# Eight-core Mamba-plus-attention kernel: needed input-projection columns first, the first parts copied inside SBUF, no separate constants block

## The chip, the cores and the metric

One Trainium2 chip, eight cores, no exchange between them. Two cores share each of the four sequences; both compute the recurrent layer for the whole sequence and the attention for half of its rows. The metric is the device time of the slowest core in microseconds (us).

## The reference, cut to what matters

x is 4 x 1024 x 512. A layernorm, then a Mamba block with an MLP behind it, then attention. The change touches the front of the Mamba block:

```python
zxbcdt = u @ in_proj_w.T                       # u: normalised twice, 1024 x 512; 1408 columns out
z, x, Bc, Cc, dt_raw = jnp.split(zxbcdt, splits, axis=-1)   # 512, 128, 128, 512, 128
dt = jax.nn.softplus(dt_raw @ dt_proj_w.T + dt_proj_b)      # 512 channels
def step(h, inp):
    x_t, dt_t, B_t, C_t = inp
    dA = jnp.exp(dt_t[..., None] * A)
    h = dA * h + (dt_t * x_t)[..., None] * B_t[:, :, None, :]
    y = jnp.einsum('bgpn,bgn->bgp', h, C_t)
```

Each of 512 channels has 32 states, so 16384 recurrences run over 1024 steps. All matmuls are done as three products of rounded heads and tails, so every operand is split: the head is a rounded copy (ScalarE), the tail is the value less the head (VectorE).

## The kernel before, in words

`build` makes the identity and loads a small `own` selector in a block of its own (L2187 to L2198), and then runs `stage12`, `stage3`, `stage4` and `stage5`. Only `build` and `stage12` change; the `own` selector is read first in `stage4`.

`stage12` works on two halves of 512 tokens. A **tile** is 128 of the 16384 recurrences (4 channels x 32 states) over the 512 tokens of a half: 128 tiles a half, 256 in all, in groups of 32 (one `it`). For a tile, TensorE spreads the dt values and the dt times x values of its channels over 128 partitions (`spread_dt` L889, `spread_dtx` L903, from the buffer `both_in`), ScalarE makes exp (L586), VectorE multiplies by B (L705) and scans (L722), GpSimd multiplies by C (L432), TensorE sums over the states (L911).

What `both_in` holds for 32 tiles is four **parts** of softplus(dt): head and tail of dt, head and tail of dt times x, each 128 channels x 512 tokens. They are made in `parts` by `part_heads` (ScalarE, L508, L509) and `part_tails` (VectorE, L693, L694). A tile w reads slot r = w % 4 of `both_in`, so the first four tiles touch all four slots.

The start, in program order on each queue:

- SP (all DMAs are issued by it): x rows of the first half (L301), five small constants (L302 to L306), four pieces of `in_w` with all 1408 columns (L308), `dt_w` (L309); then the waits: x channels to memory (`store_x`), x repeated over the four groups of 32 partitions (`repeat_x`, L249), B and C0 to memory (L257), the parts to memory (`store_parts`, L263), and `load(0)`: parts (L285), B (L290), C and x (L293, L294) back in the layout of the tiles, after a wait for the stores.
- VectorE: layernorm statistics of the first half, `normalise` (L667), then for each of the five weight pieces its tail (L797), after the first four also a tail of u (`tail_u`, L673); the tail of dt_raw (L679), softplus steps, `part_tails`.
- ScalarE: two roots, then for each piece a wait, its head (L567) and after the first four a head of u (`head_u`, L462); it waits once for all five constants. Then the spread matrix (L571), the exp table, `negA`; then what TensorE has ready: dt_raw, x, dt0, B, C0 (`bring`), the softplus steps.
- TensorE: turns u (`turn`, L857), waits for all five weight tails (L960), then the products of `OUTS[:5]` = dt_raw, x, dt0, B, C0 (L36 to L38; twelve matmuls each, dt0 three), then tile 0.

The other outputs (C1 to C3, z, dt1 to dt3, and all of the second half) are made between the tiles, at tile numbers written out in `CHUNK_AT` and `AT`; the softplus steps of those lie on GpSimd. The softplus steps count on one semaphore, `soft`, 13 a use. Loads of the later groups (`load(1)` and so on) stand in SP's order by hand and wait for the parts stored.

In the code, `ROWS` says which 128 columns of `in_w` belong to which output.

## Time and profile before

| | |
|---|---|
| runs | 1049.21, 1049.78, 1052.93 us; median 1049.78 |
| profiled execution | 1052.35 us |
| span of its slowest core (core 1) | 1050.6 us; the other cores 1031.8 to 1041.5 |
| busy on core 1 | TensorE 837.1, VectorE 758.4, GpSimd 616.5, ScalarE 467.6 us |
| mean granted TensorE clock | core 1 0.800, the others 0.805 to 0.820 |

All trace times are those of core 1 unless another is named, in us from the first instruction. A timeline row has start, length, engine, line, operation, output and inputs, count, and in brackets how long the engine had been idle and what ended it. SPq rows are DMA issues. PEclk is the granted clock of TensorE, 1.00 being the higher of its two levels, 2.4 GHz, and 0.50 being 1.2 GHz. The row of a stretch has its length, then busy time and count of TensorE, its weight loads, VectorE, ScalarE and GpSimd, then PEclk, the DMA share and GB/s.

### The profile page before, as it was taken

The page shows a single profiled execution, that of the slowest core. Times are in us where ns is not written, and L with a number is a line of the kernel's source. Part 1 is how long each engine was busy: PE and PEld are TensorE (multiplying, and loading weights), DVE is VectorE, ACT ScalarE, POOL GpSimd, SP SyncE. Part 2 cuts the span into 40 slices and gives each one's busy share as a digit, 9 for nine tenths or more (in the row PEclk, how much of TensorE's full clock was granted, in tenths as well). Part 3 has the DMA queues.
Part 4 walks back from the last instruction along what each step waited for, and adds up shares of the span by engine and source line. Part 5 has one row for each costly group of instructions (what it writes and reads, how often), then busy time and mean ns, then how long its engine had stood idle before and what let it go on. Part 6 is the DMA issues. An engine that isn't in the chain of part 4 may idle for free. (4 is left out here: it accounts for less than half of the span.)

```text
span 1050.6 us, 10404 instructions; the slowest of 8 cores (1031.8 to 1050.6 us)
## 1 busy us (share of the span) xinstructions
PE 837.1 (80%) x3420; PEld 459.1 (44%) x3420; DVE 758.4 (72%) x923; ACT 467.6 (45%) x750; POOL 616.5 (59%) x429
## 2 busy tenths in 40 slices
PE   1569979988887758878888848978788995497798
PEld 1434324334322213333433426867677883254455
DVE  5269999899999989996999916265644514457754
ACT  4344754554653453564766623332342210243252
POOL 3037768768877877896999934223231935046353
PEclk9858857669855557856999968989999997679599
DMA  6352534172062440502310058214340437915001
GB/s 171 121 121 69 132 99 114 38 167 84 31 150 80 103 136 32 150 21 61 90 41 31 0 181 250 61 61 130 111 130 1 150 136 202 222 38 155 21 1 41
DMA packets 75013, 103.34 MB, mean 98 GB/s; under 512 B 7120, under 2 KB 34000, under 8 KB 74960
## 3 DMA queue, kind: packets, MB, share of 16 engines
q1 hardware_dynamic: 74960, 102.68, 35.6%
q8 instruction: 27, 0.44, 0.2%
q14 instruction: 26, 0.21, 0.1%
HBM read 72.18 MB, written 28.31 MB: 96 GB/s over the span
## 5 line engine op out<-in xcount | busy, mean ns | idle before, releaser
L432 POOL TENSOR_TENSOR s_hc<-s_h,s_C_in 128x512 f32<-128x512 f32 x256 | 334.4, 1325 | 140.1 <-DVE s_h L722 60.6
L586 ACT ACTIVATE s_dt_ps<-s_dt_ps,s_negA 128x512 f32<-128x512 f32 x256 | 168.0, 661 | 175.7 <-PE s_dt_ps L889 174.6
L903 PE MATMUL s_dtx_ps<-s_both_in,s_spread 64*128 64x512 f32 x256 | 147.2, 609 | 82.7 <-DVE s_dtxB L705 62.9
L889 PE MATMUL s_dt_ps<-s_both_in,s_spread 64*128 64x512 f32 x256 | 162.5, 636 | 18.2 <-DVE s_h L722 18.2
L705 DVE TENSOR_TENSOR s_dtxB<-s_dtx_ps,s_B_in 128x512 f32<-128x512 f32 x224 | 150.2, 671 | 37.0 <-PE s_dtx_ps L903 36.7
L722 DVE TENSOR_TENSOR_SCAN s_h<-s_dt_ps,s_carry,s_dtxB 128x512 f32<-128x512 f32 x128 | 161.1, 1270 | 8.4 <-issue 8.4
L722 DVE TENSOR_TENSOR_SCAN s_h<-s_dt_ps,s_dtxB 128x512 f32<-128x512 f32 x128 | 154.9, 1210 | 0.6 <-DVE s_dtxB L705 0.6
L903 PEld LDWEIGHTS s_dtx_ps<-s_both_in,s_spread 64*128 64x128 f32 x256 | 55.9, 235 | 182.7 <-DVE s_dtxB L705 113.7
L1289 POOL TENSOR_TENSOR s_w_tail<-s_raw,s_w_head 128x1536 fp32r<-128x1536 f32 (+1 forms) x20 | 58.6, 2937 | 125.9 <-ACT s_w_head L1178 106.8
L911 PE MATMUL s_y_ps<-s_hc,s_gather 128*32 128x512 f32 x512 | 97.9, 849 | 2.5 <-POOL s_hc L432 2.5
L1936 POOL TENSOR_TENSOR s_row_sum<-s_row_sum,s_prob 128x1536 f32<-128x1536 f32 (+1 forms) x12 | 46.4, 3869 | 79.7 <-PE s_y_ps L2107 67.3
L889 PEld LDWEIGHTS s_dt_ps<-s_both_in,s_spread 64*128 64x128 f32 x256 | 59.0, 231 | 74.8 <-DVE s_h L722 66.2
L36 PE MATMUL s_o_ps<-x_head,in_w_head 128*128 128x512 f32 x136 | 76.5, 562 | 6.6 <-DVE s_dt_w_tail L797 3.8
L1991 DVE TENSOR_REDUCE s_mx<-s_s_ps 128x1 f32<-128x512 f32 (+1 forms) x80 | 45.7, 595 | 33.1 <-PE s_s_ps L2071 27.4
L37 PE MATMUL s_o_ps<-x_tail,in_w_head 128*128 128x512 f32 x136 | 61.8, 454 | 0.0
L38 PE MATMUL s_o_ps<-x_head,in_w_tail 128*128 128x512 f32 x136 | 61.2, 450 | 0.0
L36 PEld LDWEIGHTS s_o_ps<-x_head,in_w_head 128*128 128x128 f32 x136 | 29.1, 214 | 68.3 <-issue 59.5
L36 PE MATMUL s_gu_ps<-x_head,s_w_head 128*128 128x512 f32 x112 | 46.8, 418 | 12.4 <-ACT s_gate_up_squares L1255 9.1
L2091 PE MATMUL s_e_ps<-s_q_stack,s_k_stack 98*128 98x512 f32 (+3 forms) x128 | 47.6, 435 | 10.1 <-DMA s_q_stack<-s_nm_t 10.1
L2068 PE MATMUL s_s_ps<-s_k_stack,s_q_stack 96*128 96x512 f32 (+1 forms) x80 | 41.5, 552 | 15.9 <-DMA s_k_stack<-k_s 12.3
L403 POOL TENSOR_TENSOR s_dtxB<-s_x_repeated,s_B_in 128x512 f32<-128x512 f32 x32 | 41.2, 1286 | 22.0 <-PE s_y_ps L911 14.5
L36 PE MATMUL s_acc_ps<-s_w_head,in_w_head 128*128 128x512 f32 x88 | 36.3, 413 | 13.9 <-POOL s_w_tail L1289 13.2
(327 smaller groups left out, 1611.2 us busy)
## 6 DMA issues: line engine op xcount, KB each, us to landing
both_s<-s_parts SPq DMA_DIRECT2D x32, 256.0 KB, 2.6
s_both_in<-both_s SPq DMA_DIRECT2D x32, 256.0 KB, 5.8
s_C_in<-C_s SPq DMA_DIRECT2D x32, 256.0 KB, 7.3
s_k_stack<-k_s SPq DMA_DIRECT2D x9, 512.0 KB, 13.4
k_s<-s_k_out SPq DMA_DIRECT2D x8, 512.0 KB, 2.8
s_raw<-down_w SPq DMA_DIRECT2D x15, 256.0 KB, 4.1
s_raw<-gate_w SPq DMA_DIRECT2D x14, 256.0 KB, 3.1
s_raw<-up_w SPq DMA_DIRECT2D x14, 256.0 KB, 3.5
```

Of the source, the lines that this page charges most:

```text
L36: nc.tensor.matmul(out, w_head, x_head, start=first, stop=False)
L37: nc.tensor.matmul(out, w_head, x_tail, start=False, stop=False)
L38: return nc.tensor.matmul(out, w_tail, x_head, start=False, stop=last)
L432: nc.gpsimd.tensor_tensor(hc[:, w % 8], h[:, w % 8], C_in[:, it % 2, v % 4], ALU.mult).then_inc(multiplied, 1)
L586: nc.scalar.activation(decay(w), decay(w), ACT.Exp, scale=negA[:, i:i + 1]).then_inc(exp_done, 1)
L705: nc.vector.tensor_tensor(dtxB[:, w % BRING], dtx_ps[:, POSITION[w] % 2], B_in[:, it % 2], ALU.mult).then_inc(b_done, 1)
L722: nc.vector.tensor_tensor_scan(h[:, w % 8], decay(w), dtxB[:, w % BRING], start, ALU.mult, ALU.add).then_inc(scanned, 1)
L889: nc.tensor.matmul(decay(w), spread[0:64, q], both_in[0:64, u, r, :], start=True, stop=True).then_inc(dt_ready, 1)
L903: nc.tensor.matmul(dtx_ps[:, n % 2], spread[64:P, q], both_in[64:P, u, r, :], start=True, stop=True).then_inc(dtx_ready, 1)
L911: last = nc.tensor.matmul(y_ps[STATE * r:STATE * (r + 1), :], gather[:, q], hc[:, (GROUP * g + r) % 8], start=q == 0, stop=q == TILES // G ...
L1289: nc.gpsimd.tensor_tensor(tail, source, head.bitcast(F32), ALU.subtract).then_inc(w_ready, 1)
L2091: nc.tensor.matmul(e_ps[:, hh, cols], k_st[0:QK + 2, it, hh, P * blk:P * (blk + 1)], q_st[0:QK + 2, it, hh, first_query(blk):OWN], start=T ...
```

## The change

- The columns of `in_w` are put in another order on the host, so that dt_raw, x, B and C0 are columns 0 to 511 (`FIRST`). The four pieces are loaded and split in two: those 512 columns first, then, behind the constants and `dt_w`, the other 896. TensorE waits for each first piece as it uses it, for `dt_w` at dt0, and for all nine at C1.
- The block of its own goes: the identity is made at the head of GpSimd's part of `stage12`, `own` is loaded behind the weights.
- For the first 32 tiles, x and B go from SBUF to SBUF (x_in, B_in), C0 still by memory, and the parts go from `parts` to `both_in` in 16 copies of 64 KB, four for each slot r, with a semaphore for each slot; TensorE waits at tiles 0 to 3 for the slot that the tile uses.
- `part_heads` and `part_tails` release head and tail of log and of the product with x one by one; a use counts 14 on `soft`.

```diff
     EARLY = 5
-    ROWS = {"dt_raw": 10, "x": 4, "B": 5} | {f"C{m}": 6 + m for m in range(4)} | {f"z{m}": m for m in range(4)}
+    ROWS = {"dt_raw": 0, "x": 1, "B": 2} | {f"C{m}": 3 + m for m in range(4)} | {f"z{m}": 7 + m for m in range(4)}
+    FIRST = 4 * P
...
-    NORM_STEPS, SOFT_STEPS = 15, 13
+    NORM_STEPS, SOFT_STEPS = 15, 14
...
         w_loaded = [sem(f"w_loaded{n}") for n in range(NC + 1)]
-        const_loaded, x_loaded = sem("const_loaded"), sem("x_loaded")
+        const_loaded, x_loaded, rest_loaded = sem("const_loaded"), sem("x_loaded"), sem("rest_loaded")
+        first_parts = [sem(f"first_parts{r}") for r in range(REP)]
...
-        weights = [(w_raw[c], w_head[:, c, :], w_tail[:, c, :], norm1[:, c:c + 1]) for c in range(NC)]
+        def in_columns(c, cols):
+            return w_raw[c][:, cols], w_head[:, c, cols], w_tail[:, c, cols], norm1[:, c:c + 1]
+
+        weights = [in_columns(c, slice(0, FIRST)) for c in range(NC)]
         weights.append((dtw_raw, dtw_head[:, :], dtw_tail[:, :], 1.0))
+        rest = [in_columns(c, slice(FIRST, FF)) for c in range(NC)]
+        ALL_W = len(weights) + len(rest)
+        to_load = lambda it: 16 * (4 + DMAS * (it // 2)) if it % 2 == 0 else 16 * DMAS * (it // 2 + 1)
...
                         sp.wait_ge(y_out, it - 1)
-                    else:
-                        sp.wait_ge(A_ready, 1)
-                    sp.wait_ge(parts_stored, 64 * (it + 1))
+                    sp.wait_ge(parts_stored, 64 * it)
...
                 sp.dma_start(norm1[:, :], d["norm1"]).then_inc(const_loaded, 16)
+                for c in range(NC):
+                    sp.dma_start(w_raw[c][:, 0:FIRST], d["in_w"][P * c:P * (c + 1), 0:FIRST]).then_inc(w_loaded[c], 16)
...
                 sp.dma_start(norm2[:, :], d["norm2_blocks"]).then_inc(const_loaded, 16)
+                sp.dma_start(dtw_raw, d["dt_w"]).then_inc(w_loaded[NC], 16)
                 for c in range(NC):
-                    sp.dma_start(w_raw[c], d["in_w"][P * c:P * (c + 1), :]).then_inc(w_loaded[c], 16)
-                sp.dma_start(dtw_raw, d["dt_w"]).then_inc(w_loaded[NC], 16)
+                    sp.dma_start(w_raw[c][:, FIRST:FF], d["in_w"][P * c:P * (c + 1), FIRST:FF]).then_inc(rest_loaded, 16)
+                sp.dma_start(persist["own"][:, :], d["own"]).then_inc(persist["own_loaded"], 16)
...
+                first = slice(0, STATE)
...
                 repeat_x(0, 0)
+                for n in range(4):
+                    sp.dma_start(x_in[STATE * n:STATE * (n + 1), 0], x_ch[first, :]).then_inc(cx_loaded[0], 16)
+                sp.wait_ge(o_free[bank(0, "B")], freed(0, "B"))
+                for n in range(4):
+                    sp.dma_start(B_in[STATE * n:STATE * (n + 1), 0], staged[first, STAGED.index("B"), :]).then_inc(loaded[0], 16)
+                store(0, "C0")
+                store(0, "B")
+                sp.wait_ge(A_ready, 1)
+                staged_all(0, "C0")
+                for n in range(4):
+                    sp.dma_start(C_in[STATE * n:STATE * (n + 1), 0],
+                                 d["C_s"][0, :, 0:TT].rearrange("(r n) t -> n r t", n=STATE)).then_inc(cx_loaded[0], 16)
+                sp.wait_ge(soft, SOFT_STEPS)
+                for r in range(REP):
+                    for n in range(4):
+                        sp.dma_start(both_in[STATE * n:STATE * (n + 1), 0, r].bitcast(F32),
+                                     parts[STATE * r:STATE * (r + 1), n, :]).then_inc(first_parts[r], 16)
                 repeat_x(0, 1)
-                store(0, "B")
-                store(0, "C0")
-                store_parts(0, 0)
-                load(0)
...
                     sp.wait_ge(y_stored[u], 32)
-                sp.wait_ge(parts_stored, 64 * ITS)
+                sp.wait_ge(parts_stored, 64 * (ITS - 1))
...
                 sp.wait_ge(h_stored, 16)
+                sp.wait_ge(persist["own_loaded"], 16)
...
                     it, n = w // TILES, by_pool(w)
-                    pool.wait_ge(loaded[it % 2], 16 * DMAS * (it // 2 + 1))
+                    pool.wait_ge(loaded[it % 2], to_load(it))
...
+                nc.gpsimd.memset(ident[:, :], 0.0).then_inc(persist["ident_ready"], 1)
+                pool.wait_ge(persist["ident_ready"], 1)
+                nc.gpsimd.affine_select(out=ident[:, :], in_=ident[:, :], compare_op=ALU.not_equal, fill=1.0, base=0,
+                                        pattern=[[-1, P]], channel_multiplier=1).then_inc(persist["ident_ready"], 1)
...
                             act.wait_ge(x_stored, 16 * t)
+                            act.wait_ge(cx_loaded[0], 16 * CX_DMAS)
...
                         n = len(STAGED) * t + STAGED.index(name)
+                        if n == 4:
+                            act.wait_ge(loaded[0], 64)
...
                     n = NC * t + m
-                    act.wait_ge(soft, SOFT_STEPS * n + 11)
-                    if n:
-                        act.wait_ge(parts_stored, 64 * n)
-                    nc.scalar.activation(parts[:, 0, :].bitcast(F32R), log_w, ACT.Copy)
+                    act.wait_ge(soft, SOFT_STEPS * n + 10)
+                    if n > 1:
+                        act.wait_ge(parts_stored, 64 * (n - 1))
+                    elif n:
+                        for r in range(REP):
+                            act.wait_ge(first_parts[r], 64)
+                    nc.scalar.activation(parts[:, 0, :].bitcast(F32R), log_w, ACT.Copy).then_inc(soft, 1)
+                    act.wait_ge(soft, SOFT_STEPS * n + 12)
...
                         head_u(0, n)
+                act.wait_ge(rest_loaded, 64)
+                for raw, head, _, scale in rest:
+                    nc.scalar.activation(head, raw, ACT.Copy, scale=scale).then_inc(w_head_done, 1)
...
                     nc.vector.tensor_tensor(parts[:, 1, :].bitcast(F32R), log_w, parts[:, 0, :], ALU.subtract)
+                    dve.wait_ge(soft, SOFT_STEPS * (NC * t + m) + 13)
...
                     if v == 0:
-                        dve.wait_ge(loaded[it % 2], 16 * DMAS * (it // 2 + 1))
+                        dve.wait_ge(loaded[it % 2], to_load(it))
...
                     normalise(0, s)
-                for n, (raw, head, tail, scale) in enumerate(weights):
+                for n, (raw, head, tail, scale) in enumerate(weights + rest):
...
                         pe.wait_ge(o_free[n % 2], n // 2)
+                    if t == 0 and c == 0 and name == "C1":
+                        pe.wait_ge(w_ready, ALL_W)
...
                     if w == first_of[it]:
-                        pe.wait_ge(loaded[u], 16 * DMAS * (it // 2 + 1))
+                        pe.wait_ge(loaded[u], to_load(it))
+                    if w < REP:
+                        pe.wait_ge(first_parts[w], 64)
...
                     turn(0, s)
-                pe.wait_ge(w_ready, NC + 1)
...
                     for c in range(chunks(name)):
+                        if name == "dt_raw":
+                            pe.wait_ge(w_ready, c + 1)
+                        if name == "dt0":
+                            pe.wait_ge(w_ready, len(weights))
...
         ident_ready = ctx.enter_context(nc.semaphore("ident_ready"))
-        persist = dict(own=own, ident=ident, mean_all=mean_all, rstd_all=rstd_all, ident_ready=ident_ready)
-        with nc.Block() as block:
-            @block.sync
-            def _(sp):
-                sp.dma_start(own[:, :], d["own"]).then_inc(own_loaded, 16)
-                sp.wait_ge(own_loaded, 16)
-
-            @block.gpsimd
-            def _(pool):
-                nc.gpsimd.memset(ident[:, :], 0.0).then_inc(ident_ready, 1)
-                pool.wait_ge(ident_ready, 1)
-                nc.gpsimd.affine_select(out=ident[:, :], in_=ident[:, :], compare_op=ALU.not_equal, fill=1.0, base=0,
-                                        pattern=[[-1, P]], channel_multiplier=1).then_inc(ident_ready, 1)
+        persist = dict(own=own, own_loaded=own_loaded, ident=ident, mean_all=mean_all, rstd_all=rstd_all, ident_ready=ident_ready)
...
+    in_w = np.asarray(L0_attn_in_proj_w).T
+    in_order = np.concatenate([np.arange(P * m, P * (m + 1)) for m in (10, 4, 5, 6, 7, 8, 9, 0, 1, 2, 3)])
     arrays = {
-        "in_w": transposed(L0_attn_in_proj_w), "dt_w": transposed(L0_attn_dt_proj_w),
+        "in_w": np.ascontiguousarray(in_w[:, in_order]), "dt_w": transposed(L0_attn_dt_proj_w),
```

## Rows read from the trace of the kernel before

**Rows 1.** Timeline of TensorE, the first row after 41 us.
```profile
60.79 0.76 PE L903 MATMUL s_dtx_ps<-s_both_in,s_spread 64*128 64x512 f32 x1 [19.44 <-DMA s_B_in<-B_s]
```

**Rows 2.** Timeline of all engines, 0 to 27 us.
```profile
0.81 0.38 SPq L2190 DMA_DIRECT2D own_selector<-own  x1
...
3.05 0.38 SPq L301 DMA_DIRECT2D s_x_rows<-x  x1
...
9.06 0.51 SPq L309 DMA_DIRECT2D s_dtxB<-dt_w  x1
...
14.51 1.46 ACT L567 ACTIVATE in_w_head<-s_hc,s_norm 128x1408 fp32r<-128x1408 f32 x1
...
16.88 1.68 DVE L797 SCALAR_TENSOR_TENSOR in_w_tail<-s_hc,s_norm,in_w_head 128x1408 fp32r<-128x1408 f32 x1
...
19.31 1.08 PE L857 MATMUL s_o_ps<-ident,s_x_rows 128*128 128x128 f32 x4 [1.62 <-DVE x_tail L673]
...
23.11 0.62 ACT L567 ACTIVATE s_dt_w_head<-s_dtxB 128x512 fp32r<-128x512 f32 x1
...
26.34 0.31 ACT L574 ACTIVATE s_negA<-s_negA 128x128 f32<-128x128 f32 x1
26.39 0.29 PEld L36 LDWEIGHTS s_o_ps<-x_head,in_w_head 128*128 128x128 f32 x1 [4.21 <-DVE s_dt_w_tail L797]
```

**Rows 3.** DMA issues, 0 to 62 us: KB each, median us from issue to landing.
```profile
s_x_rows<-x SPq DMA_DIRECT2D x2, 1024.0 KB, 7.0
...
s_x_repeated<-s_x_channels SPq DMA_DIRECT2D x12, 64.0 KB, 2.0
s_dtxB<-dt_w SPq DMA_DIRECT2D x1, 256.0 KB, 11.8
...
C_s<-s_staged SPq DMA_DIRECT2D x1, 256.0 KB, 2.2
```

**Rows 4.** Timelines of ScalarE, VectorE and TensorE, 31 to 48 us.
```profile
31.92 0.60 ACT L470 ACTIVATE s_dt_raw_head<-s_o_ps 128x512 fp32r<-128x512 f32 x1 [5.27 <-PE s_o_ps L38]
...
32.55 0.69 DVE L679 TENSOR_TENSOR s_dt_raw_tail<-s_o_ps,s_dt_raw_head 128x512 fp32r<-128x512 f32 x1 [6.21 <-ACT s_dt_raw_head L470]
...
34.76 0.40 PE L36 MATMUL s_o_ps<-s_dt_raw_head,s_dt_w_head 128*128 128x512 f32 x1
...
44.21 0.69 DVE L229 TENSOR_TENSOR s_softplus<-s_softplus,s_x_repeated 128x512 f32<-128x512 f32 x1
...
46.72 0.68 DVE L694 TENSOR_TENSOR s_parts<-s_softplus,s_parts 128x512 fp32r<-128x512 f32 x1
```

**Rows 5.** Timeline of SP's queue, 35 to 54 us.
```profile
35.95 4.93 SPq L249 DMA_DIRECT2D s_x_repeated<-s_x_channels  x8
42.51 0.33 SPq L257 DMA_DIRECT2D B_s<-s_staged  x1
...
51.57 1.74 SPq L285 DMA_DIRECT2D s_both_in<-both_s  x4
```

**Rows 6.** Landing of the four both_in loads issued at 51.57 to 52.9 us.
```profile
DMA to landing us min/median/max: 4.3/5.5/6.5
```

**Rows 7.** Timeline of TensorE, 64 to 68 us: tiles 3 and 4.
```profile
64.70 0.79 PE L903 MATMUL s_dtx_ps<-s_both_in,s_spread 64*128 64x512 f32 x1
...
67.00 0.79 PE L903 MATMUL s_dtx_ps<-s_both_in,s_spread 64*128 64x512 f32 x1
```

**Rows 8.** Timeline of VectorE, 86 to 90 us.
```profile
87.22 1.21 DVE L722 TENSOR_TENSOR_SCAN s_h<-s_dt_ps,s_dtxB 128x512 f32<-128x512 f32 x1
...
88.93 1.21 DVE L722 TENSOR_TENSOR_SCAN s_h<-s_dt_ps,s_dtxB 128x512 f32<-128x512 f32 x1
```

**Rows 9.** Waits of VectorE, 60.5 to 130 us: total us, times, longest us.
```profile
DVE s_dtxB L705 <- PE s_dtx_ps L903: 17.3, 6, 14.2
```

**Rows 10.** Stretch 70 to 80 us on core 1, then on core 5.
```profile
70.00:80.00 10.00, 10.00 (x24) 5.14 (x23) 9.04 (x12) 8.08 (x13) 7.86 (x7) 0.50 0.07 26
...
70.00:80.00 10.00, 9.50 (x37) 4.31 (x35) 10.00 (x13) 6.96 (x12) 8.91 (x8) 1.00 0.14 52
```

## The prediction

> **What bounds the kernel now.** The profiled execution took 1052.35 us, the span of its slowest core is 1050.6 us, so 1.75 us lie around the span. No core waits for another here, so the time is that of one core's chain. I read TensorE's timeline first, at the one long hole that the slices of the page show at its start [rows 1]: it stands still for 19.4 us before its first tile, at 60.79, and what ends the wait is the load of B_in. Nothing of the tile loop can start before that, so this is the place where the change acts: the reader should see a start of 60.8 us that is one chain and not a busy engine. Then the timeline of that chain, engine by engine [rows 2, 4, 5, 7], and the landing times of its transfers [rows 3, 6].
>
> The chain is: x is loaded only after the small block of its own for the own selector and the identity, at 3.05 us instead of 0.81; the rows are normalised and turned; VectorE alternates the tails of five weight pieces with four tails of u; TensorE starts the products at 26.39, when the last weight tail is done (its row names that tail as releaser) [rows 2]. dt_raw, x and dt0 follow, then the softplus steps to the parts, ready at 46.72+0.68 = 47.4 [rows 4]. Then 13.4 us pass with no engine at work: parts to memory, parts and B back [rows 5], first tile at 60.79 [rows 1].
>
> Once the loop runs, VectorE has hardly a gap: of its 17.3 us of waits between 60.5 and 130 us, 14.2 are the remainder of the start [rows 9]. So a tile costs the same work wherever it begins, and what the start saves is carried to the end unless a wait inside the loop takes it.
>
> **The change, part by part.**
>
> 1. No block of its own. The x load moves from 3.05 to 0.81: **2.24 us** [rows 2]. GpSimd's two identity steps now stand ahead of its mask steps; it has nothing else to do before the first scan, and TensorE's first turn needs a normalised row anyway, so x's statistics hide this. The load of own moves behind all weights; it is used in a later stage and costs one issue there.
>
> 2. Needed columns first. The head of a 1408-column piece takes 1.46 us, its tail 1.68; 512 columns take 0.62 (the dt_w head) and 0.69 (the dt_raw tail) [rows 2, 4]. VectorE now needs, from its first weight tail on (16.88 before, 14.64 now), four weight tails and four tails of u, some 0.66 each when they follow one another: 5.3 us, to 20.0. The turns keep up: a turn of 1.1, a head of 0.6 and a tail of 0.69 make 2.4 us for every second piece, against 2.6 of VectorE's own work. TensorE no longer waits for the dt_w tail. So products start at 20.0 instead of 26.39: **6.4 us**, the 2.24 of part 1 among them.
>
> The rest of the columns (896, by the two durations above about 0.98 us a head and 1.1 a tail) is not gone. On ScalarE it is 3.9 us ahead of the 3.0 us of spread, table load and negA (from 23.11+0.62 to 26.65) [rows 2]. Before, ScalarE then stood idle 5.3 us until dt_raw came at 31.92 [rows 4]. Now: dt_w head done at 19.7, rest to 23.6, spread and negA to 26.6, while dt_raw is ready at 31.92-6.4 = 25.5. Its head is 1.1 us late, but dt0 began 34.76-33.24 = 1.5 us after the dt_raw tail, because x's twelve matmuls lay between. So this costs nothing as long as the rest lands by about 20.1. The last weight piece landed 11.8 us after its issue at 9.1, at 20.9 [rows 3] with the same bytes in all; 2.24 earlier is 18.6, and behind an extra set of four transfers I take 19.5. x landed at 10.05, the 3.1 MB behind it by 20.9: 3.5 us for 1 MB, while x itself took 7.0 less the 2.0 of any copy, 5 us [rows 3]. If the cut pieces all move as x did, the rest lands at 7.8+3.1*5 = 23.4 and 3.3 us are lost; the constants, now behind the first pieces and needed by the first head, would be late with it. I take no loss, since the bytes and the number of big copies are nearly the same, and keep 3.3 for the range.
>
> 3. The parts' heads are split in two with separate releases: the log head and log tail now lie beside the multiply by x. The chain from 44.21 was multiply 0.69, two heads 1.2, two tails 1.3, to 47.4; now multiply, one head, one tail: **1.1 us**, parts at 47.4-6.4-1.1 = 39.9. In the seven later uses these steps are off the path.
>
> 4. SBUF to SBUF. What SP does now has to be counted as a queue. B's staged copy ends at 42.45 on the old clock (its store starts at 42.51) [rows 5], 36.05 on the new. From there: four B_in copies from SBUF. The eight x repeats of the same shape cost 4.93 us, 0.62 each [rows 5], so 2.4 us; C0's store, and its landing after 2.2 us [rows 3]; four C_in loads at the 0.45 of both_in's: 1.8. SP comes to the wait for the parts at 36.05+2.4+2.2+1.8 = **42.5**, 2.6 us after they are ready: SP is late next, so the 1.1 us of step 3 are worth nothing by themselves. Then 16 copies of 64 KB, 0.6 each. The first four are issued by 44.9, but stand behind 1 MB of C_in: the both_in loads of the same size landed 4.3 to 6.5 us after their own issue, the last 7.85 us after the first issue [rows 5, 6], 1.2 us for 256 KB. That puts C_in at 40.65+7.85 = 48.5 and four copies of 64 KB behind it, a quarter of 1.2 each, at 49.7. **Tile 0 at 49.9 instead of 60.79.** The 16th copy is issued at 42.5+15*0.6 = 51.5 and lands 2.1 later (repeats: 2.0 [rows 3]): 53.6. TensorE reaches tile 3 at 49.9+3.9 = 53.8 by its old pace (60.79 to 64.70 [rows 1, 7]). So tile 3 starts at 53.8 instead of 64.70: **10.9 us earlier**, and later tiles use parts already there.
>
> The rows show that 64 KB take 0.6 us of SP, where a 256 KB both_in load takes 0.44 [rows 5], so a byte costs SP five times as much. The Trainium skill has a rule that speaks against this step (DMA: Bandwidth & Descriptors, Rules for kernel authors): coalesce small transfers, under 64 KB it is mostly overhead. The trace agrees on the issue cost. Worked out from the rows: if the cost of all 16 copies lay ahead of tile 0, it would start at 53.7, tile 3 at 57.6, a gain of 7.1 instead of 10.9. A tile waits only for its own four here, so I take 10.9 and keep the other as a rival.
>
> 5. What else moves. The second x repeat is issued after the 16 copies, at 52.1 to 54.5; its user is at tile 11, 20 us later. x_in, B and C0 waits ahead of reuse (third C, second x) are met long before. Load of tiles 32 on waits only for the second parts as before, tile for tile.
>
> **Sum.** 6.4 (products) + 4.5 (from parts to tile 3: 64.70-47.4 = 17.3 before, 53.8-41.0 = 12.8 now, with 41.0 the old parts time less 6.4) = 10.9 us. Against the profiled execution 1052.35-10.9 = 1041.45; the median of the three runs, 1049.78, lies 2.57 below the profiled one, so I expect a median of 1038.9, said as **1039**.
>
> **The rivals.**
>
> A, data late: the cut pieces move at x's pace, the rest lands at 23.4, dt_raw's head and with it B's copy are 3.3 us late. Gain 7.6: 1042.2. For it: x's own pace; against: x was the first copy of all, and what came behind it was faster.
>
> B, SP or the queue hands the copies out slower: at 1.0 us a copy instead of 0.6 tile 3 starts at 59.6 and the gain is 5.1: 1044.7, no change that can be told (about 0.5%, 5.2 us, is what a measurement tells). For it: two SBUF sides of 32 partitions each; against: eight like copies landed 2.0 us after issue each [rows 3].
>
> C, the gain is given back inside the loop by some 6 to 10 us, through the second half's turn or the loads of later tiles: 1045 to 1049, taken as 1046. Against it: VectorE's waits [rows 9], which leave no stall in the loop that an earlier start could lengthen.
>
> D, slower: TensorE at its low clock. After its idle stretch core 1 still had a granted clock of 0.50 (1.2 of 2.4 GHz) from 70 to 80 us [rows 10], and a tile took 2.30 us (64.70 to 67.00 [rows 7]), against 1.71 a few tiles later (87.22 to 88.93 [rows 8]); core 5, as idle before, had 1.00 from 70 to 80 [rows 10]. Fed by single copies, TensorE starts with pauses again. If that keeps the low clock for more tiles of the first pass, each costs 0.59: 19 more tiles eat the 10.9 us, and 30 (those from the fourth to the turn of the second half) would give 1057. It decides at 19. For it: core 1's eight or more slow tiles; against: how the first four tiles are fed says nothing on the tiles after the fourth, which come as before. TensorE: Matmul & The Clock Gate (its Part 1) in the Trainium skill says that activity is what releases the clock; on core 5 the trace agrees, on core 1 it had not come 19 us after the first tile.
>
> E, more: the slowest core loses its slow tiles as well (core 5 did not have them), another 3 to 5 us: 1035.
>
> F, the small copies are paid ahead of the loop after all, by the skill's rule on coalescing: gain 7.1, 1042.7. Against: the wait of each tile is for its own four.
>
> That the change does not do what it says would be a loop start that moves by the 2.24 us of the block alone: 1047.5; it is in C's chance.
>
> **How the numbers follow.** Forecast 0.56 (its own range 1035 to 1043), A 0.14, F 0.05, E 0.06, B 0.07, C 0.07, D 0.05. Faster by over 0.5% means below 1044.5: forecast, A, F and E, 0.81. Within: B and C, 0.14. Slower: D, 0.05. The range leaves out D and the outer parts of C and B and takes in the term bounds and the scatter of the slowest core: 1032 to 1046.
>
> **What would show each step.** x load at 0.8 and products at 20 (steps 1, 2); ScalarE's dt_raw head within 1.5 us of the product; SP issuing parts at 42.5, not waiting for them; tile 0 near 50 and tile 3 near 54; tile 32 and the end of the stage both some 11 us earlier on each core. I am wrong if tile 3 is not before 58, or if the lead at tile 3 is not there at the end of the stage.

## Result and profile after

The changed kernel took 1037.64 us (median of 1037.71, 1035.36, 1052.08 and 1037.58), the kernel before 1049.49 (1047.15 to 1052.93). Most of these kernels have a slow execution now and then, with the cores of one die at a lower granted clock, as the one of 1052.08 here; the medians count these executions, the ratios and gains leave them out, and two profiles below, of "no block only" and of "VectorE late", are of such executions. The ratio is 0.9877, 95% interval [0.984, 0.9915]: faster by 9 to 17 us. Timed again in another session it took 1038.42, ratio 0.989 [0.9858, 0.9921]. The profiled execution took 1037.71 us; its slowest core, core 7, has a span of 1035.8, the others 1021.3 to 1032.1.

The same places as in the rows of before, now on core 7. First SP's queue, with start, length, line, what it moves and count:

```profile
0.81 0.42 SPq L307 DMA_DIRECT2D s_x_rows<-x  x1
...
1.81 1.47 SPq L310 DMA_DIRECT2D s_hc<-in_w  x2
...
33.56 2.44 SPq L327 DMA_DIRECT2D s_x_in<-s_x_channels  x4
37.61 2.36 SPq L330 DMA_DIRECT2D s_B_in<-s_staged  x4
40.01 0.57 SPq L265 DMA_DIRECT2D C_s<-s_staged  x1
40.63 0.46 SPq L265 DMA_DIRECT2D B_s<-s_staged  x1
42.63 1.74 SPq L336 DMA_DIRECT2D s_C_in<-C_s  x4
44.41 10.04 SPq L341 DMA_DIRECT2D s_both_in<-s_parts  x16
```

x is issued at 0.81 (3.05 before [rows 2]). The 16 copies take 10.04 us to issue, 0.63 each, and start 1.8 us behind the first C_in load. When they land is in the DMA issues of 0 to 62 us (KB each, median us from issue to landing):

```profile
s_x_rows<-x SPq DMA_DIRECT2D x2, 1024.0 KB, 7.7
s_C_in<-C_s SPq DMA_DIRECT2D x4, 256.0 KB, 7.3
s_both_in<-s_parts SPq DMA_DIRECT2D x16, 64.0 KB, 5.2
...
s_x_repeated<-s_x_channels SPq DMA_DIRECT2D x12, 64.0 KB, 2.0
```

64 KB from SBUF to SBUF land after 2.0 us as repeats and as x_in or B_in copies, but after 5.2 (median) as both_in copies: these are issued behind C_in. Now ScalarE, VectorE and TensorE on the way to the parts:

```profile
20.52 0.62 ACT L602 ACTIVATE s_dt_w_head<-s_dtxB 128x512 fp32r<-128x512 f32 x1
21.04 1.96 ACT L607 ACTIVATE in_w_head<-s_hc,s_norm 128x896 fp32r<-128x896 f32 x2
22.90 1.96 ACT L607 ACTIVATE in_w_head<-s_h,s_norm 128x896 fp32r<-128x896 f32 x2
...
27.46 0.31 ACT L612 ACTIVATE s_negA<-s_negA 128x128 f32<-128x128 f32 x1
27.68 0.58 ACT L498 ACTIVATE s_dt_raw_head<-s_o_ps 128x512 fp32r<-128x512 f32 x1
```

```profile
9.35 2.47 DVE L669 BATCH_NORM_STATS2 s_stats<-s_x_rows 128x6 f32<-128x512 f32 x4 [9.35 <-DMA s_x_rows<-x]
...
39.31 0.69 DVE L237 TENSOR_TENSOR s_softplus<-s_softplus,s_x_repeated 128x512 f32<-128x512 f32 x1
40.03 0.69 DVE L731 TENSOR_TENSOR s_parts<-s_softplus,s_parts 128x512 fp32r<-128x512 f32 x1
40.69 0.69 DVE L733 TENSOR_TENSOR s_parts<-s_softplus,s_parts 128x512 fp32r<-128x512 f32 x1
```

```profile
21.50 0.76 PE L36 MATMUL s_o_ps<-x_head,in_w_head 128*128 128x512 f32 x1 [1.51 <-DVE x_tail L711]
...
53.56 0.76 PE L946 MATMUL s_dtx_ps<-s_both_in,s_spread 64*128 64x512 f32 x1 [17.13 <-DMA s_both_in<-s_parts]
...
54.60 0.79 PE L946 MATMUL s_dtx_ps<-s_both_in,s_spread 64*128 64x512 f32 x1 [0.25 <-DMA s_both_in<-s_parts]
...
55.70 0.79 PE L946 MATMUL s_dtx_ps<-s_both_in,s_spread 64*128 64x512 f32 x1 [0.31 <-DMA s_both_in<-s_parts]
...
58.00 0.79 PE L946 MATMUL s_dtx_ps<-s_both_in,s_spread 64*128 64x512 f32 x1
```

The reader should see three things. The products start at 21.50 instead of 26.39 [rows 2], behind an x that landed 8.5 us after its issue on this core. The second heads of the weights (896 columns) lie in front of dt_raw's head without a gap and find their data there. And the hole in front of tile 0 is hardly shorter than before, 17.13 us against 19.44 [rows 1], and ends with a both_in copy; from parts ready (41.4) to tile 3 (58.0) it is 16.6 us against 17.3 before.

Cores differ by 1 to 3 us at each of these points, so the experiments are read by means over the eight cores. "Lead at tile 3" is how much earlier the scan of tile 3 starts in the profiled execution than in the one of before (67.1 us there), and "gain" is how much lower the mean time of the eight cores, over all executions compared, is than that of the kernel before in the same session, with its standard error. The changed kernel: lead 6.6 and, in the second session, 8.1; gain 10.8±0.7.

### The profile page after: what moved, and what is told of

Read it like the earlier page. It is cut to its first block and busy times, and to the rows that moved or that the text cites. A ratio compares the mean times of both kernels' runs of the same rounds, so it can differ in the third digit from the quotient of the medians.

```text
span 1035.8 us, 10415 instructions; the slowest of 8 cores (1021.3 to 1035.8 us)
## 1 busy us (share of the span) xinstructions
PE 828.3 (80%) x3420; PEld 456.8 (44%) x3420; DVE 760.2 (73%) x927; ACT 468.1 (45%) x754; POOL 617.3 (60%) x429
## 5 line engine op out<-in xcount | busy, mean ns | idle before, releaser
L946 PE MATMUL s_dtx_ps<-s_both_in,s_spread 64*128 64x512 f32 x256 | 144.1, 596 | 79.0 <-DVE s_dtxB L744 60.9
L930 PE MATMUL s_dt_ps<-s_both_in,s_spread 64*128 64x512 f32 x256 | 160.0, 625 | 19.2 <-DVE s_h L761 19.2
L954 PE MATMUL s_y_ps<-s_hc,s_gather 128*32 128x512 f32 x512 | 95.5, 829 | 1.7 <-POOL s_hc L460 1.7
L36 PE MATMUL s_o_ps<-x_head,in_w_head 128*128 128x512 f32 x136 | 71.9, 529 | 4.3 <-DVE x_tail L814 2.8
L37 PE MATMUL s_o_ps<-x_tail,in_w_head 128*128 128x512 f32 x136 | 58.3, 428 | 0.0
L38 PE MATMUL s_o_ps<-x_head,in_w_tail 128*128 128x512 f32 x136 | 57.6, 424 | 0.0
L36 PE MATMUL s_gu_ps<-x_head,s_w_head 128*128 128x512 f32 x112 | 47.0, 419 | 12.2 <-ACT s_gate_up_squares L1301 9.0
```

Of the source, the lines that this page charges most:

```text
L36: nc.tensor.matmul(out, w_head, x_head, start=first, stop=False)
L37: nc.tensor.matmul(out, w_head, x_tail, start=False, stop=False)
L930: nc.tensor.matmul(decay(w), spread[0:64, q], both_in[0:64, u, r, :], start=True, stop=True).then_inc(dt_ready, 1)
L946: nc.tensor.matmul(dtx_ps[:, n % 2], spread[64:P, q], both_in[64:P, u, r, :], start=True, stop=True).then_inc(dtx_ready, 1)
L954: last = nc.tensor.matmul(y_ps[STATE * r:STATE * (r + 1), :], gather[:, q], hc[:, (GROUP * g + r) % 8], start=q == 0, stop=q == TILES // G ...
```

## Experiments

| kernel | products start | tile 3 | lead | gain | ratio |
|---|---|---|---|---|---|
| before | 25.8 | 67.1 | | | 1 |
| changed (two profiles) | 20.9, 20.0 | 60.5, 59.0 | 6.6, 8.1 | 10.8±0.7 | 0.989 [0.9858, 0.9921] |
| no block only | 24.1 | 65.8 | 1.3 | 1.7±1.0 | 0.9978 [0.9948, 1.0008] |
| columns only | 22.0 | 63.6 | 3.5 | 4.9±0.9 | 0.9943 [0.9915, 0.9971] |
| split heads only | 26.0 | 66.0 | 1.1 | 1.2±1.1 | 1.0006 [0.9976, 1.0036] |
| changed, by memory | 20.1 | 60.6 | 6.5 | 8.2±0.8 | 0.9949 [0.9922, 0.9976] |
| changed, heads together | 19.9 | 59.2 | 7.9 | 10.4±1.0 | 0.9912 [0.988, 0.9945] |
| changed, C_in last | 20.0 | 54.6 | 12.5 | 10.5±1.1 | 0.9901 [0.9867, 0.9935] |
| changed, C_in by ScalarE | 20.2 | 58.5 | 8.6 | 10.8±0.8 | 0.9902 [0.9863, 0.9941] |
| changed, C_in between | 20.2 | 60.1 | 7.0 | 8.2±1.4 | 0.993 [0.9894, 0.9966] |
| changed, constants first | 19.7 | 58.7 | 8.4 | 8.3±1.7 | 0.9919 [0.989, 0.9949] |
| changed, GpSimd late | 20.2 | 59.3 | 7.8 | 11.6±1.3 | 0.9909 [0.9879, 0.994] |
| changed, VectorE late | 20.4 | 62.7 | 4.4 | 6.8±1.0 | 0.9955 [0.9924, 0.9985] |

### The parts of the change, one at a time

Heads and tails of the parts released together again:

```diff
-    NORM_STEPS, SOFT_STEPS = 15, 14
+    NORM_STEPS, SOFT_STEPS = 15, 13
...
-                    act.wait_ge(soft, SOFT_STEPS * n + 10)
+                    act.wait_ge(soft, SOFT_STEPS * n + 11)
...
-                    nc.scalar.activation(parts[:, 0, :].bitcast(F32R), log_w, ACT.Copy).then_inc(soft, 1)
-                    act.wait_ge(soft, SOFT_STEPS * n + 12)
+                    nc.scalar.activation(parts[:, 0, :].bitcast(F32R), log_w, ACT.Copy)
...
-                    dve.wait_ge(soft, SOFT_STEPS * (NC * t + m) + 13)
```

> The change, with the two heads and the two tails of the parts released together as before. The change gave some 12 us, but the first tiles moved by only 6.5 us (mean over the cores), so 3 to 5 us came from inside or behind the tile loop. Theory S (the split does it: in each later use ScalarE no longer stands still for GpSimd's product with the exps of the next tiles queued behind): the first tile moves by less than 0.3 us against the change, since SP is late anyway, and the time is 2.5 to 4 us above the change's, some 1040 to 1042. Theory L (luck of the clock, and the start): within 1 us of the change's 1037.6, and ScalarE's wait for GpSimd's product is back at 10 us at no cost.

The time did not change (1039.62, gain 10.4 against 10.8). The same edit alone on the kernel before:

> The kernel before, with only the split release of the parts' heads and tails. Theory S: 1.1 us at the first tile, and 2.5 to 4 us more through the loop: 3.5 to 5 us faster than before. Theory L: 1.1 us faster, which this measurement can hardly tell from nothing.

Tile 3 is 1.1 us earlier, as worked out, and the gain of 1.2±1.1 is too small to be told from none. Step 4 undone, the rest of the change kept (parts, x and B by memory, as before):

```diff
-                for n in range(4):
-                    sp.dma_start(x_in[STATE * n:STATE * (n + 1), 0], x_ch[first, :]).then_inc(cx_loaded[0], 16)
...
-                        sp.dma_start(both_in[STATE * n:STATE * (n + 1), 0, r].bitcast(F32),
-                                     parts[STATE * r:STATE * (r + 1), n, :]).then_inc(first_parts[r], 16)
...
+                store_parts(0, 0)
+                load(0)
```

> The change, with the first 32 tiles' x, B and parts by memory as before (no copies inside SBUF). The start then has the parts at 41.4 and tile 0 about 13.4 us later, at 54.8, tile 3 at 58.7. By my sum in the prediction the copies were worth 4.5 us less what SP lost; by the trace of the change they are worth only 0.7 us at tile 3 (58.0), because they stand behind C_in. So: time 0.5 to 1.5 us above the change's. If the prediction's 4.5 us hold in some other way: 3 to 5 us above.

Its median is 1043.02. From the start of the products to tile 3 it needs 40.5 us, the changed kernel 39.6 and 39.0: so the copies bring about 1.2 us at tile 3. In time they bring 2.6±1.1 (10.8 less 8.2), which lies between the two values expected. Then the other two, each put alone on the kernel before; the changed kernel was timed beside them again:

> The kernel before, without the block of its own (the identity at the head of GpSimd's part, own loaded behind the weights). Prediction's step 1: x is issued at 0.8 and lands 2.24 us earlier, at 7.85, since the constants follow it as before, and tile 0 and the end come 2.2 us earlier: mean over the cores 1035.8. In the change x landed at 9.35; if that was the pieces of weights right behind x, it lands here at 7.9; if it was the earlier start itself, at 9.3 here too and the gain is 0.7 us.

> The kernel before, with only the needed columns loaded and split first (block kept, parts by memory, heads together). Prediction's step 2 alone: products 4.2 us earlier (26.39 to 22.2) if x lands as before at 10.1; with x 1.5 us late behind the pieces of weights, as the change showed it, 2.7 to 3 us earlier. Mean over the cores 1034 to 1035.5.

> The change itself again, beside its relatives on one chip, since the slowest core scatters by some 5 us and the mean over the cores of one run by some 2. All theories: mean over the cores near 1026.5 to 1027.5, against 1038.0 before. If the copies inside SBUF are worth what the first tiles show (0.1 us at tile 3 against the kernel with the first parts by memory), it is within 1.5 us of that kernel's 1029.8; if they are worth 3 us or more by another way, it stays at 1026.4.

The block's end moves the products by 1.7 us, the columns move them by 3.8, and the gains are 1.7±1.0 and 4.9±0.9. 1.7, 4.9 and 1.2 add to 7.8±1.7, and all three together, the kernel by memory, gave 8.2±0.8: the parts add up, as far as these errors can tell.

### Why the copies bring so little at tile 3

C_in's four loads moved behind the 16 copies:

```diff
-                sp.wait_ge(A_ready, 1)
-                staged_all(0, "C0")
-                for n in range(4):
-                    sp.dma_start(C_in[STATE * n:STATE * (n + 1), 0],
...
                 sp.wait_ge(soft, SOFT_STEPS)
                 for r in range(REP):
                     for n in range(4):
...
+                sp.wait_ge(A_ready, 1)
+                staged_all(0, "C0")
+                for n in range(4):
+                    sp.dma_start(C_in[STATE * n:STATE * (n + 1), 0],
```

> The change, with the four C_in loads (1 MB) issued behind the 16 copies of the parts instead of ahead of them. Theory Q (the copies stand behind C_in in the DMA queues): SP reaches the copies at about 41.4 instead of 44.4, the fourth lands 2.0 to 2.6 us after its issue instead of 7, tile 0 starts at 46 instead of 53.6, tile 3 at 53.5 instead of 58.0, GpSimd's first product waits for C_in to some 60 and catches up, and the time falls by 3 to 5 us below the change's 1037.6. Rival (copies with both sides on 32 partitions are slow by themselves): landing stays above 4 us, tile 3 gains at most the 3 us of the earlier issue. Second rival: GpSimd, late by some 10 us, holds the scans from tile 8 on, and nothing is gained.

TensorE's timeline on core 7, and its DMA issues from 30 to 62 us:

```profile
42.20 0.76 PE L946 MATMUL s_dtx_ps<-s_both_in,s_spread 64*128 64x512 f32 x1 [9.06 <-DMA s_both_in<-s_parts]
44.59 0.79 PE L946 MATMUL s_dtx_ps<-s_both_in,s_spread 64*128 64x512 f32 x1 [1.59 <-DMA s_both_in<-s_parts]
47.05 0.79 PE L946 MATMUL s_dtx_ps<-s_both_in,s_spread 64*128 64x512 f32 x1 [1.67 <-DMA s_both_in<-s_parts]
49.55 0.79 PE L946 MATMUL s_dtx_ps<-s_both_in,s_spread 64*128 64x512 f32 x1
```

```profile
s_both_in<-s_parts SPq DMA_DIRECT2D x16, 64.0 KB, 2.0
s_C_in<-C_s SPq DMA_DIRECT2D x4, 256.0 KB, 4.8
```

With nothing ahead of them the copies land in 2.0 us, and the tiles start every 2.4 us, as fast as four copies of 0.6 us can be issued. Tile 3 is 4.4 to 5.9 us earlier than in the changed kernel. On core 7 the first copy is issued at 38.28, as soon as the parts are ready (38.25), where the changed kernel's SP came 3.0 us after them. So what held the changed kernel's tiles was the 1 MB of C_in ahead of the copies, by its own issue and by its transfer, not the number of the copies.

But the end did not move (median 1037.54, gain 10.5). What took the lead back stands in the timelines of VectorE and GpSimd on core 7, to 90 us:

```profile
78.33 5.05 DVE L731 TENSOR_TENSOR s_parts<-s_softplus,s_parts 128x512 fp32r<-128x512 f32 x1
83.30 0.68 DVE L733 TENSOR_TENSOR s_parts<-s_softplus,s_parts 128x512 fp32r<-128x512 f32 x1
```

```profile
56.35 9.17 POOL L460 TENSOR_TENSOR s_hc<-s_h,s_C_in 128x512 f32<-128x512 f32 x7 [46.80 <-DMA s_C_in<-C_s]
...
77.87 4.95 POOL L460 TENSOR_TENSOR s_hc<-s_h,s_C_in 128x512 f32<-128x512 f32 x4
```

GpSimd waited for C_in until 56.35, then ran seven products back to back, and had no gap until 82.82. VectorE reaches the second parts' tail at 78.33, just as GpSimd runs four products back to back, and this tail, 0.68 us long by itself, takes 5.05 us and ends 0.5 us after that run. Here is the same place in the changed kernel (core 7):

```profile
87.11 0.92 DVE L731 TENSOR_TENSOR s_parts<-s_softplus,s_parts 128x512 fp32r<-128x512 f32 x1
87.96 1.77 DVE L733 TENSOR_TENSOR s_parts<-s_softplus,s_parts 128x512 fp32r<-128x512 f32 x1
```

```profile
83.73 5.44 POOL L460 TENSOR_TENSOR s_hc<-s_h,s_C_in 128x512 f32<-128x512 f32 x4
```

Both tails together take 5.7 us in one and 2.6 in the other, and the first tail takes 3.67 to 5.43 us on seven of the eight cores of the kernel with C_in last. The eighth, core 2, comes to it 3.3 us after GpSimd's run began, as core 7 of the changed kernel does:

```profile
82.54 0.94 DVE L731 TENSOR_TENSOR s_parts<-s_softplus,s_parts 128x512 fp32r<-128x512 f32 x1
```

```profile
79.20 5.41 POOL L460 TENSOR_TENSOR s_hc<-s_h,s_C_in 128x512 f32<-128x512 f32 x4
```

From the scan of tile 15 to that of tile 17, between which the tails lie, core 2 takes 7.2 us, the other seven 8.8 to 12.2 (mean of all eight 10.2), the cores of the changed kernel 7.0 to 7.3. On cores 0 and 3 1.5 us of it is VectorE's wait for GpSimd's last softplus step. So 3 us of the extra lead are lost at this place; by tile 34 the mean scan starts 2.1 us earlier than in the changed kernel's first profile and 0.4 earlier than in its second. That the tail waited for GpSimd is read from these times; no run took GpSimd's products away to prove it. It is 3 of the 4 us by which the mean way from tile 3 to tile 34 is longer here (74.0 us against 70.2 and 69.9). The fourth is lost before tile 15, most of it on cores 2 and 6; why is not shown.

C_in loaded from ScalarE's queue instead, so that SP's copies do not stand behind it:

```diff
-                sp.wait_ge(A_ready, 1)
-                staged_all(0, "C0")
-                for n in range(4):
-                    sp.dma_start(C_in[STATE * n:STATE * (n + 1), 0],
...
                 part_heads(0, 0)
+                slot0 = STAGED.index("C0")
+                act.wait_ge(staged_stored[slot0], 16)
+                for n in range(4):
+                    act.dma_start(C_in[STATE * n:STATE * (n + 1), 0],
```

> The change, with the four C_in loads issued by ScalarE, which is idle between the last head of the parts and tile 0, instead of by SP ahead of the 16 copies. With C_in last, tile 3 came 5.9 us earlier but only 2.1 us were left at tile 34, where VectorE stood 5 us in the parts' tails of tile 16 because GpSimd, 9 us late through C_in, was behind with the softplus steps. Theory Q+G (copies behind C_in, and GpSimd's start both count): SP issues the copies at 41.4, tile 0 at 46 to 48, tile 3 at 52 to 54, GpSimd's first product directly behind scan 0, tile 34 some 4 to 5 us earlier than with the change, time 3 to 5 us below it (mean over the cores 1022 to 1024). Rival (the DMA engines are shared, so the 1 MB of C_in holds the copies whichever queue issues it): first copies land at 49 or later, tile 3 no earlier than 56, gain below 2 us.

Its timeline on core 7 shows the issues at 41.69 beside SP's copies from 40.45 on, and the landings:

```profile
41.69 1.87 ACTq L618 DMA_DIRECT2D s_C_in<-C_s  x4
```

```profile
DMA to landing us min/median/max: 2.0/5.3/6.9
```

The very first copies land in 2.0 to 2.2 us, the fourth already not before 47.62, and the later ones take up to 6.9: another queue did not keep C_in from slowing them. Tile 0 starts at 47.76 on this core, but tile 1 only at 51.67 and tile 3 at 55.08, and the gain is the changed kernel's (10.8±0.8). The theory was right on tile 0, the rival on the rest. The Trainium skill (DMA: Bandwidth & Descriptors, Queues, rings and completion order) says that an engine's completion signal lands only after every earlier write of that DMA engine, those of other queues too. The trace agrees with that, but plain sharing of the engines would look the same.

C_in between the copies of slots 1 and 2:

```diff
-                sp.wait_ge(A_ready, 1)
-                staged_all(0, "C0")
-                for n in range(4):
-                    sp.dma_start(C_in[STATE * n:STATE * (n + 1), 0],
...
                 for r in range(REP):
+                    if r == 2:
+                        sp.wait_ge(A_ready, 1)
+                        staged_all(0, "C0")
+                        for n in range(4):
+                            sp.dma_start(C_in[STATE * n:STATE * (n + 1), 0],
```

> The changed kernel with the four C_in loads between the copies of slots 1 and 2 instead of ahead of all copies. The queue serves in order: tile 0 at 44 and tile 1 at 46.5, the copies of slots 2 and 3 stand behind C_in, tile 2 at 51 to 52, tile 3 at 53 to 54 instead of 58.0 on core 7, GpSimd's first product at 51 instead of 57. Theory V: 4 to 5 us reach the end, core mean 1022.5, median 1033.5. Rival, from the run with C_in behind all copies, which had tile 3 5.9 us earlier and ended as before: an earlier start than the changed kernel's is taken back by the first 34 tiles, which then wait for GpSimd's softplus steps; core mean 1026, median 1037.5. Here GpSimd starts early, so the rival should hold less than there.

```profile
44.09 0.76 PE L947 MATMUL s_dtx_ps<-s_both_in,s_spread 64*128 64x512 f32 x1 [9.18 <-DMA s_both_in<-s_parts]
46.49 0.79 PE L947 MATMUL s_dtx_ps<-s_both_in,s_spread 64*128 64x512 f32 x1 [1.61 <-DMA s_both_in<-s_parts]
55.56 0.79 PE L947 MATMUL s_dtx_ps<-s_both_in,s_spread 64*128 64x512 f32 x1 [8.27 <-DMA s_both_in<-s_parts]
```

Tiles 0 and 1 came where they were expected, tile 2 did not: its copies, issued from 47.10 on, came at 55.6 on core 7, behind a C_in issued at 45.13. So tile 3 was where the changed kernel has it, and the gain was no larger (8.2±1.4). I had put the time that 1 MB holds the queue too low once more.

### Does what the loop starts with reach the end?

Six extra products on VectorE ahead of tile 0:

```diff
+                    if w == 0:
+                        dve.wait_ge(dtx_ready, POSITION[w] + 1)
+                        for n in range(6):
+                            nc.vector.tensor_tensor(h[:, 2 + n], B_in[:, 0], B_in[:, 0], ALU.mult).then_inc(made, 1)
+                        dve.wait_ge(made, 14)
```

> The changed kernel with six extra products of 128x512 on VectorE (0.67 us each, 4.0 us in all) ahead of the first tile's product with B, so that every tile starts 4.0 us later and GpSimd's first product too. Theory V: all of it reaches the end, core mean 1030.7, median 1042. Theory of slack: where the start of the loop is 4 us late, waits of the first 34 tiles shrink and less than 2 us reach the end, core mean below 1028.7. Theory G says 4.0 as well, since GpSimd starts 4 late.

```profile
49.72 3.70 DVE L742 TENSOR_TENSOR s_h<-s_B_in 128x512 f32<-128x512 f32 x6 [11.10 <-PE s_dtx_ps L951]
```

They took 3.70 us (core 7). The gain fell from 10.8 to 6.8, by 4.0±1.3, and against the next kernel, timed beside this one, by 4.8±1.6: within these errors a delay of VectorE at the start of the loop reaches the end whole. The matching delay of GpSimd:

```diff
+                    if w == 0:
+                        for n in range(3):
+                            nc.gpsimd.tensor_tensor(hc[:, 5 + n], C_in[:, 0, 0], C_in[:, 0, 0], ALU.mult).then_inc(made, 1)
+                        pool.wait_ge(made, 11)
```

> The changed kernel with three extra products of 128x512 on GpSimd (1.27 us each, 3.8 us in all) ahead of its first product with C; nothing else is changed. So far the times follow the start of GpSimd's first product (core mean of the time: 1038 with a start at 65.3, 1030 at 58.9, 1027 at 55.6) about as well as that of tile 3. Theory V: VectorE alone carries the start to the end, GpSimd catches up in the loop: core mean as the changed kernel's, 1026.7 within 1, median 1038. Theory G: GpSimd's start is carried to the end whole: core mean 1030.5, median 1042. In between (some 2 us) means that GpSimd catches up in part.

```profile
48.69 3.03 POOL L456 TENSOR_TENSOR s_hc<-s_C_in 128x512 f32<-128x512 f32 x3 [39.14 <-DMA s_C_in<-C_s]
53.47 1.28 POOL L464 TENSOR_TENSOR s_hc<-s_h,s_C_in 128x512 f32<-128x512 f32 x1 [1.74 <-DVE s_h L765]
```

This run tells nothing about theory G. As core 3 shows, GpSimd did the extra work while it would have waited for the first scan, so its first product came no later (mean 55.1, in the changed kernel 56.3 and 54.9). I had overlooked that in the changed kernel C_in lands before the first scan.

The last question was whether the weight pieces behind x slow it down:

```diff
-                for c in range(NC):
-                    sp.dma_start(w_raw[c][:, 0:FIRST], d["in_w"][P * c:P * (c + 1), 0:FIRST]).then_inc(w_loaded[c], 16)
                 sp.dma_start(dt_bias[:, :], d["dt_b"]).then_inc(const_loaded, 16)
...
+                for c in range(NC):
+                    sp.dma_start(w_raw[c][:, 0:FIRST], d["in_w"][P * c:P * (c + 1), 0:FIRST]).then_inc(w_loaded[c], 16)
```

> The changed kernel with the four small constants issued ahead of the first pieces. Theory: the pieces issued right behind x slow its landing, from 6.4 us without them to 7.0 to 7.8 with them, as the mean of eight cores. Then x lands 6.4 to 6.7 us after its issue here, the statistics end 0.5 us earlier, and the first piece, issued 2 us later, still lands before 12.5; products start 0.5 us earlier as a mean (19.7). Rival: the landing of x scatters by 1 us with the core and has nothing to do with what is behind it: 7.0 to 7.8 again. In both the time is within 1.5 us of the changed kernel's 1038.

x landed 6.75 us after its issue, as a mean of eight cores. The means with pieces right behind it are 6.75 to 7.8 (ten profiles), those with the constants between 6.4, 6.5, 6.7 and 6.75. The two groups touch, but their means, 7.1 and 6.6, differ by 0.5 us: so much the pieces cost x, and the rest of the 8.5 of core 7 was scatter. The products start at 19.7, the earliest of all; the time (gain 8.3±1.7) cannot be told from the changed kernel's. No version tried is faster than the changed kernel.

## Why the prediction was right, and where it was not

The total was right: 1039 was forecast for 1037.64, and 10.9 us for a gain of 10.8±0.7 (11.9 by the two medians). The steps to it were not all right, and part of the agreement is luck.

- **Step 1, 2.24 us.** The products moved by 1.7, the time by 1.7±1.0. Right within these errors.
- **Step 2, products at 20.0.** On core 7 21.50, as a mean 20.9 and 20.0 in two profiles, 5.4 us earlier than before instead of 6.4. The size was slightly high: x landed up to 1.5 us later than on the old clock, of which the pieces behind it explain 0.5. On core 7 this is the whole miss: from x's landing on, the steps took what was forecast. The rest of the columns landed in time and cost nothing: from the products to the parts it took 21.0 us before and 19.9 now, which is the 1.1 of step 3. So rival A's mechanism did not occur. (In rival A's landing time, 7.8 and 15.5 add to 23.3, not 23.4.)
- **Step 3, 1.1 us.** Alone it gave 1.1 at tile 3; within the change, where SP is late next, taking it out moved nothing. Right on both counts, within 1 us.
- **Step 4, 4.5 us from parts to tile 3.** This is the step that failed. On core 7 SP came to the copies at 44.41, 3.0 us after the parts; 2.6 were forecast. The failing term is C_in and the copies behind it: I had C_in landed 7.85 us after its first issue and the first copies 1.2 us later. C_in landed after 9.7 us (42.63 to 52.3), and tile 0 came at 53.56, 10.9 us after C_in's first issue instead of 9.25. Then tiles 1 and 2 waited for copies too, so tile 3 came 4.4 us after tile 0 instead of 3.9. From the products to tile 3 core 7 took 36.5 us where the forecast had 33.8; of these 2.7 us, 1.7 lie between C_in's first issue and tile 0, 0.5 between tiles 0 and 3, and 0.5 ahead of C_in's issue. As a mean, products to tile 3 took 41.3 us before and 39.3 now, 2.0 us won in place of 4.5, step 3 included. The run with C_in last shows the cause: it won 6.7.

  The term was sized by another transfer of the same bytes, the both_in loads (5.5 us as a median [rows 6]). C_in's own loads took longer, 7.3 us in the DMA issues above, and as long in the kernel before, if behind other loads (DMA issues of core 1, 0 to 62 us):

```profile
s_C_in<-C_s SPq DMA_DIRECT2D x4, 256.0 KB, 7.3
```

  But with C_in last they took 4.8 us on core 7. So the time of this 1 MB depends on what moves beside it, on this core or on others: over the eight cores it landed 7.8 to 10.0 us after its first issue in the two profiles of the changed kernel and 8.0 to 11.0 in the one with C_in last, so 7.85 was the best case. What decides within this range is not shown.
- **Rival B**, slower copies at SP, did not occur: they went out at 0.63 us each (0.6 forecast).
- **Rival F** gave almost this start (tile 3 at 57.6; it was 58.00 on core 7), by another mechanism. The rule on coalescing in the Trainium skill, as I had worked it out, would have put the issue of all 16 copies ahead of the loop. The run with C_in last has tile 0 at 42.20, when more than half of its 16 copies were not yet issued (0.61 us each from 38.28 on), so this is not what happened.
- **The lead at the end.** I had named two signs of being wrong. The first, tile 3 not before 58, was met exactly on the slowest core (58.00) and on no other (54.98 to 57.50). The second, a lead that is gone at the end of the stage, was not met.
- **What made up for step 4.** The lead at tile 3 was 6.6 and 8.1 us where 10.9 were forecast, and the gain was 10.8±0.7. Some 3 us more than the start explains came later, and no experiment located them. Leads come from one profile each, and the two of the changed kernel differ by 1.5 us. Over the seven kernels with the whole start or all but the copies, without those with C_in last and VectorE late, the gain is 2.1 us above the lead as a mean; over the three with one part alone, which rest on the same profile of before, 0.7. So nearer 2 us than 3 are to be explained, and part of that can be scatter between executions. VectorE's idle time between 140 and 330 us (mean of cores) is 7.3 us before and 6.0 and 5.1 in the changed kernel, but it does not follow the gain: it is 5.7 with the split alone (gain 1.2) and 4.8 with VectorE late (gain 6.8). That GpSimd's earlier start helps stays possible: its first product comes at 56.3 and 54.9 in the changed kernel and at 58.9 by memory, at nearly the same tile 3. Against it speaks the kernel with C_in between, where that product comes earliest of all, at 53.0, with tile 3 at 60.1, and the gain is 8.2±1.4; the experiment meant to test it did not delay it. So the total was right partly because an unexplained gain covered step 4's miss.
- **Rival C** has a mechanism after all, though not in the changed kernel: with C_in last, 12.5 us of lead at tile 3 became a gain of 10.5, and 3 us were lost at the tail beside GpSimd's run.
- **Rivals D and E.** Core 7 had 0.81 as mean clock, before's core 1 0.80; tiles 2 and 3 were 2.30 us apart, as tiles 3 and 4 before [rows 7], and on core 7 the stretch from 70 to 80 us had a clock of 1.00, where before's core 1 had 0.50 [rows 10]. So D did not occur. E's condition was met on the slowest core: from the scan of tile 3 to that of tile 15 core 1 before took 26.8 us, core 7 now 23.7. But it was met by chance and not by the change, for core 6 of the changed kernel took 26.1, and the mean of the cores went from 23.9 to 23.5 only. A forecast for the slowest core got these 3 us without having counted them.

## What to carry to other kernels

Count a small copy's landing by what stands ahead of it in the queue and on the DMA engines, not by its own time: 64 KB took 2.0 us alone and 5.2 behind 1 MB, and with the 1 MB on another queue still 5.3. Take the time of a large transfer as a range and not from one row: the 1 MB of C_in took 7.8 to 11.0 us from its first issue, by core and kernel, where the forecast had 7.85. A wait that moves to a later transfer has to be followed to every engine that uses the data: putting C_in last freed TensorE, and by the times in the traces the gain went back through GpSimd's backlog. And cost a shortened start by experiments that undo one part, since a total can be right while one of its terms is off by more than half.

## What was unexpected of the hardware

A VectorE subtraction of two SBUF operands took 0.68 us just behind a run of four GpSimd products and up to 5.43 beside one, ending some 0.5 us after the run. VectorE's multiply by B, whose other operand is in PSUM, showed nothing of the kind (0.66 to 0.69).

The Trainium skill (SBUF — State Buffer, Who interferes with whom) says that a VectorE instruction with two SBUF inputs contends with a GpSimd instruction that reads SBUF, and that this contention is an exclusive lock. The traces agree on which pairs are hit. What they add is how long it can last: with C_in last, VectorE waited on seven cores through three or four GpSimd instructions in a row (up to 4.96 us together, 1.24 each), not through one. It is not always so. On core 7 of the changed kernel and core 2 of the one with C_in last, VectorE came 3.3 us into the run and got in between two instructions: its first tail took 0.92 and 0.94 us, GpSimd's run of four 5.44 and 5.41 instead of 4.95, and the second tail waited for the last product (1.77 and 1.75). What decides between the two is not shown.
